# Layer norms of a cross-attention and feed-forward kernel: small columns on GpSimd, rows written by ScalarE

**Profile.** The page is one execution under the profiler, slowest core; times in us unless marked ns, Lnnn a source line. Parts: engine busy times, 40 slices in busy tenths (PEclk is TensorE's granted clock), DMA queues, the critical chain, the costliest instruction groups (busy, mean ns, idle before and its releaser), DMA issues.

```text
span 898.8 us, 27292 instructions
## 1 busy us (share of the span) xinstructions
PE 817.1 (91%) x9024; PEld 766.9 (85%) x9024; DVE 781.8 (87%) x1358; ACT 461.5 (51%) x839; POOL 503.6 (56%) x490
## 2 busy tenths in 40 slices
PE   4577999999999999999999999999999999999886
PEld 3467998889888888988888899888889988889886
DVE  6856999999999999999999999999999999998663
ACT  4233555565545556554555555456555544655442
POOL 5444576655556666555666655566565556655230
PEclk9677999999999999999999999999999999999999
DMA  7443444443334444334444433344443334434110
GB/s 244 132 132 97 139 137 127 138 145 110 116 123 135 125 136 145 111 117 120 135 125 136 147 113 115 118 135 125 136 148 114 115 117 134 125 107 121 48 49 24
DMA packets 106494, 110.41 MB, mean 123 GB/s; under 512 B 13664, under 2 KB 93408, under 8 KB 106208
## 3 DMA queue, kind: packets, MB, share of 16 engines
q1 hardware_dynamic: 103200, 109.23, 40.6%
q10 hardware_dynamic: 3264, 0.79, 0.4%
HBM read 32.91 MB, written 8.39 MB: 46 GB/s over the span
## 4 chain that ended last, share of the span: by engine, by line
PE 70%; DVE 14%; issue 6%; ACT 3%; DMA 1%; POOL 1%; DVEq 1%; ACTq 0%; POOLq 0%; SPq 0%
PE bank_A L693 23%; PE bank_B L693 16%; PE scores L707 12%; PE bank_C L693 10%; DVE hid_lo L570 6%; PE attn_ps L744 5%; DVE minus_max L550 4%; PE bank_C L754 2%; PE bank_A L754 1%; ACT hid L434 1%; DVE max_parts L555 1%; ACT hid_hi L441 1%; DMA q_rows<-max_rows 1%; PE attn_ps L725 1%; DMA denom<-attn_raw 1%
## 5 line engine op out<-in xcount | busy, mean ns | idle before, releaser
L419 ACT ACTIVATE probs<-scores 128x1024 f32<-128x1024 f32 x128 | 127.2, 1021 | 122.6 <-PE scores L707 122.6
L550 DVE TENSOR_REDUCE minus_max<-scores 128x8 f32<-128x1024 f32 x128 | 150.4, 1215 | 17.0 <-PE scores L707 16.2
L693 PE MATMUL bank_A<-w_hi,hid_lo 128*128 128x256 f32 x512 | 150.5, 294 | 8.8 <-DVE hid_lo L570 8.7
L570 DVE TENSOR_TENSOR hid_lo<-hid,hid_hi 128x512 fp32r<-128x512 f32 x128 | 143.4, 1155 | 9.2 <-ACT hid_hi L441 9.1
L693 PE MATMUL bank_A<-w_lo,hid_hi 128*128 128x256 f32 x512 | 143.0, 279 | 0.0
L693 PE MATMUL bank_A<-w_hi,hid_hi 128*128 128x256 f32 x512 | 142.9, 279 | 0.0
L337 POOL TENSOR_TENSOR q_rest<-q_rest,q_parts 128x512 f32<-128x512 f32 x32 | 37.4, 1170 | 185.1 <-ACT q_parts L460 185.1
L608 DVE RECIPROCAL denom<-denom 128x256 f32<-128x256 f32 x64 | 111.0, 1737 | 3.7 <-DMA denom<-attn_raw 3.7
L693 PEld LDWEIGHTS bank_A<-w_hi,hid_lo 128*128 128x128 f32 x512 | 96.1, 188 | 14.5 <-ACT hid L434 10.9
L693 PEld LDWEIGHTS bank_A<-w_lo,hid_hi 128*128 128x128 f32 x512 | 96.4, 188 | 0.0
L693 PEld LDWEIGHTS bank_A<-w_hi,hid_hi 128*128 128x128 f32 x512 | 96.0, 188 | 0.0
(11 more groups left out here) (115 smaller groups left out, 2550.5 us busy)
## 6 DMA issues: line engine op xcount, KB each, us to landing
q_rows<-q_parts SPq DMA_DIRECT2D x192, 128.0 KB, 2.4
k_rows<-k_parts SPq DMA_DIRECT2D x192, 128.0 KB
x_in<-in_x SPq DMA_DIRECT2D x32, 256.0 KB, 2.7
ctx_in<-in_ctx_t SPq DMA_DIRECT2D x32, 256.0 KB, 2.9
x_res<-in_x SPq DMA_DIRECT2D x32, 256.0 KB, 2.7
numer<-attn_raw SPq DMA_DIRECT2D x32, 256.0 KB, 2.4
denom<-attn_raw SPq DMA_DIRECT2D x32, 256.0 KB, 2.4
out<-x_bias SPq DMA_DIRECT2D x32, 256.0 KB, 2.2
```

The source lines that it names most:

```text
L419: nc.scalar.activation(probs[:, half * 8:half * 8 + 8, :], scores[half][:, :, :], ACT.Exp, scale=SCORE_SCALE).then_inc(probs_done, 1)
L550: nc.vector.tensor_reduce(minus_max[:, half * 8:half * 8 + 8], scores[half][:, :, :], axis=AX.X, op=ALU.max, negate=True).then_inc(max_don ...
L570: nc.vector.tensor_tensor(hid_lo[:, 2 * i:2 * i + 2, :], hid[i % 3][:, :, :], hid_hi[:, 2 * i:2 * i + 2, :].bitcast(fp32), ALU.subtract).t ...
L693: ins = nc.tensor.matmul(out_ap, lhs(a, k), rhs(b, k), start=first and n == 0, stop=last and n == len(runs) - 1)
```

**Timings so far.**

| what | value |
|---|---|
| median of three runs | 893.86 us |
| the profiled execution: its own time, its span | 900.64 us, 898.8 us |
| granted TensorE clock, mean | 0.973 |
| PE busy | 817.1 us, 91% |
| DVE busy | 781.8 us, 87% |
| POOL busy | 503.6 us, 56% |
| ACT busy | 461.5 us, 51% |
| DVE L544, rows of both norms | 32.0 us for xn, 26.0 us for x2n, 64 each |
| DVE L539, epsilon | 22.7 us for n_var, 5.4 us for c_var, 32 each |
| POOL L366 and L380, power | 34.9 us for n_rstd, 22.4 us for c_rstd, 32 each |
| ACT idle ahead of L419 (exponentials) | 122.6 us, waiting for PE scores |
| ACT idle ahead of L409 (max_rows) | 105.3 us, nearly all waiting for PE attn_ps |

**Reference program.**

```python
def layernorm(x):                      # eps = 1e-5, over the last axis
    return (x - mean(x)) / sqrt(var(x) + eps)

def xattn(values, keys, query, mask):
    v, k, q = values @ Wv + bv, keys @ Wk + bk, query @ Wq + bq      # 16 heads of 16
    energy = where(mask == 0, -1e20, einsum('nqhd,nkhd->nhqk', q, k))
    attn = softmax(energy / sqrt(16), axis=3)
    return einsum('nhqk,nkhd->nqhd', attn, v) @ Wo + bo

x = x + xattn(ctx, ctx, layernorm(x), mask)
x = x + relu(layernorm(x) @ W1 + b1) @ W2 + b2
```

**Patch.** GpSimd takes the epsilon, the power and a new shift, minus mean times rstd, on two columns. ScalarE writes the rows as rstd times x plus shift, the second norm's after xnT_hi and ahead of the first max_rows, the first norm's after the last hid_hi and ahead of the second pair of exponentials. VectorE keeps the statistics alone. Semaphores follow.

```diff
+            def rstd_and_shift(st, stage, mv, var, rstd, shift, ag, var_done, pow_done, shifted, used):
+                alone(pool, pool_passed, ag, st.count(stage, GB, GB))
+                alone(pool, pool_passed, used, st.count(stage, GB, 0))
+                nc.gpsimd.tensor_scalar(var[:, :], mv[:, :, 1], EPS, 1.0, ALU.add, ALU.mult).then_inc(var_done, 1)
+                alone(pool, pool_passed, var_done, st.count(stage, 1, 1))
+                nc.gpsimd.tensor_tensor(rstd[:, :], var[:, :], minus_half[:, :], ALU.pow).then_inc(pow_done, 1)
+                alone(pool, pool_passed, pow_done, st.count(stage, 1, 1))
+                for j in range(GB):
+                    nc.gpsimd.tensor_scalar(shift[:, j:j + 1], mv[:, j, 0:1], rstd[:, j:j + 1], -1.0, ALU.mult,
+                                            ALU.mult).then_inc(shifted, 1)
...
                 if st.has("N"):
-                    alone(pool, pool_passed, n_var_done, st.count("N", 1, 1))
-                    nc.gpsimd.tensor_tensor(n_rstd[:, :], n_var[:, :], minus_half[:, :], ALU.pow).then_inc(n_pow, 1)
+                    rstd_and_shift(st, "N", n_mv, n_var, n_rstd, n_shift, n_ag, n_var_done, n_pow, n_shifted, xn_done)
...
                 if st.has("C"):
-                    alone(pool, pool_passed, c_var_done, st.count("C", 1, 1))
-                    nc.gpsimd.tensor_tensor(c_rstd[:, :], c_var[:, :], minus_half[:, :], ALU.pow).then_inc(c_pow, 1)
+                    rstd_and_shift(st, "C", c_mv, c_var, c_rstd, c_shift, c_ag, c_var_done, c_pow, c_shifted, x2n_done)
+                    alone(pool, pool_passed, x2_done, st.count("C", 1, 1))
...
+                def normalise(stage, src, rstd, shift, shifted, dst, used, done):   # on ScalarE
+                    alone(act, act_passed, shifted, st.count(stage, GB, GB))
+                    alone(act, act_passed, used, st.count(stage, 1, 0))
+                    for j in range(GB):
+                        nc.scalar.activation(dst[:, j, :], src[:, j, :], ACT.Identity, bias=shift[:, j:j + 1],
+                                             scale=rstd[:, j:j + 1]).then_inc(done, 1)
...
                     transposed_hi("A", "xnT", xnT_mm, xnT_hi, xnT_hi_done, q_mm, st.count("A", 1, 0))
+                if st.has("G"):
+                    normalise("G", x2, c_rstd, c_shift, c_shifted, x2n, x2T_mm, x2n_done)
...
                     hidden_hi(3)
+                if st.has("N"):
+                    normalise("N", x_in[st.parity("N")], n_rstd, n_shift, n_shifted, xn, xnT_mm, xn_done)
...
-                def statistics(stage, src, stats, mv, var, bn, ag, var_done):
+                def statistics(stage, src, stats, mv, bn, ag, shifted):
                     for j in range(GB):
                         nc.vector.bn_stats(stats[:, j, :], src[:, j, :]).then_inc(bn, 1)
+                    alone(dve, dve_passed, shifted, st.count(stage, GB, 0))
+                    alone(dve, dve_passed, bn, st.count(stage, GB, GB))
                     for j in range(GB):
-                        alone(dve, dve_passed, bn, st.count(stage, GB, GB))
                         nc.vector.bn_aggr(mv[:, j, :], stats[:, j, :]).then_inc(ag, 1)
-                    dve.wait_ge(ag, st.count(stage, GB, GB))
-                    nc.vector.tensor_scalar_add(var[:, :], mv[:, :, 1], EPS).then_inc(var_done, 1)
-
-                def normalise(stage, src, mv, rstd, pow_done, dst, done):
-                    alone(dve, dve_passed, pow_done, st.count(stage, 1, 1))
-                    for j in range(GB):
-                        nc.vector.tensor_scalar(dst[:, j, :], src[:, j, :], mv[:, j, 0:1], rstd[:, j:j + 1],
-                                                ALU.subtract, ALU.mult).then_inc(done, 1)
...
-                if st.has("G"):
-                    alone(dve, dve_passed, x2T_mm, st.count("G", 1, 0))
-                    normalise("G", x2, c_mv, c_rstd, c_pow, x2n, x2n_done)
...
-                if st.has("N"):
-                    alone(dve, dve_passed, xnT_mm, st.count("N", 1, 0))
-                    normalise("N", x_in[st.parity("N")], n_mv, n_rstd, n_pow, xn, xn_done)
...
+                    alone(dve, dve_passed, x2n_done, st.count("C", GB, 0))
                     nc.vector.tensor_tensor(x2[:, :, :], BANK_OF["o"][:, :, :], x_res[:, :, :], ALU.add).then_inc(x2_done, 1)
```

More of the change, by code:

```diff
@@ L122, in build @@
         n_stats, n_mv = sb("n_stats", [P, GB, 6]), sb("n_mv", [P, GB, 2])
-        n_var, n_rstd = sb("n_var", [P, GB]), sb("n_rstd", [P, GB])
+        n_var, n_rstd, n_shift = sb("n_var", [P, GB]), sb("n_rstd", [P, GB]), sb("n_shift", [P, GB])
         xn = sb("xn", [P, GB, E])
@@ L148, in build @@
         c_stats, c_mv = sb("c_stats", [P, GB, 6]), sb("c_mv", [P, GB, 2])
-        c_var, c_rstd = sb("c_var", [P, GB]), sb("c_rstd", [P, GB])
+        c_var, c_rstd, c_shift = sb("c_var", [P, GB]), sb("c_rstd", [P, GB]), sb("c_shift", [P, GB])
         x2n = sb("x2n", [P, GB, E])
@@ L170, in build @@
         res_loaded, out_stored = sem("res_loaded"), [sem("out_stored0"), sem("out_stored1")]
-        n_bn, n_ag, n_var_done, n_pow = sem("n_bn"), sem("n_ag"), sem("n_var_done"), sem("n_pow")
+        n_bn, n_ag, n_var_done = sem("n_bn"), sem("n_ag"), sem("n_var_done")
+        n_pow, n_shifted = sem("n_pow"), sem("n_shifted")
         xn_done, xnT_mm, xnT_hi_done, xnT_lo_done = sem("xn_done"), sem("xnT_mm"), sem("xnT_hi_done"), sem("xnT_lo_done")
@@ L187, in build @@
         res_bias, x2_done, x2_bias_done = sem("res_bias"), sem("x2_done"), sem("x2_bias_done")
-        c_bn, c_ag, c_var_done, c_pow = sem("c_bn"), sem("c_ag"), sem("c_var_done"), sem("c_pow")
+        c_bn, c_ag, c_var_done = sem("c_bn"), sem("c_ag"), sem("c_var_done")
+        c_pow, c_shifted = sem("c_pow"), sem("c_shifted")
         x2n_done, x2T_mm, x2T_hi_done, x2T_lo_done = sem("x2n_done"), sem("x2T_mm"), sem("x2T_hi_done"), sem("x2T_lo_done")
@@ L653, in run_step @@
                     alone(dve, dve_passed, x_loaded[par], st.count_alternate("N", 16, 16))
-                    statistics("N", x_in[par], n_stats, n_mv, n_var, n_bn, n_ag, n_var_done)
+                    statistics("N", x_in[par], n_stats, n_mv, n_bn, n_ag, n_shifted)
                 if st.has("B"):
@@ L671, in run_step @@
                     alone(dve, dve_passed, x2_bias_done, st.count("C", 1, 0))
+                    alone(dve, dve_passed, x2n_done, st.count("C", GB, 0))
                     nc.vector.tensor_tensor(x2[:, :, :], BANK_OF["o"][:, :, :], x_res[:, :, :], ALU.add).then_inc(x2_done, 1)
                     alone(dve, dve_passed, x2_done, st.count("C", 1, 1))
-                    statistics("C", x2, c_stats, c_mv, c_var, c_bn, c_ag, c_var_done)
+                    statistics("C", x2, c_stats, c_mv, c_bn, c_ag, c_shifted)
                 if st.k == 0:
```

**Predicted.** It took TensorE to bound the kernel, with one regular stall of about 1 us a step; 0.2 of 0.5 us counted per step, 32 x 0.2 = 6.4 us, gave 887 us, between 873 and 901.

**Effect.** Slower: a run takes 2.6% more time than it did.

The changed kernel takes 918.3 us (median of four runs, 917.91 to 919.82) against 893.96 us: ratio 1.0264, 95% interval 1.0225 to 1.0303. It is 24 us slower, although VectorE is busy for 72.7 us less.

The account below looks back on a forecast made before the run.

Parts of the forecast that it names:

- only TensorE's waits count: Whole step: TensorE is busy in nearly all of about 26 us, so only time taken from its one regular stall counts.
- rows on ScalarE cost nothing: Rows of both norms: ScalarE gets them where it idles anyway (122.6 and 105.3 us), so moving them costs nothing.
- small VectorE operations are held until GpSimd is through with a long one: Both maxima: n_var and the casts seem held until GpSimd's k_rest, numer or x_res ends, read from nearly equal end times.
- 0.2 us per step would be gained at the second maxima by taking n_var away: Second maxima: they can start about 0.5 us sooner without n_var (0.78 us); 0.2 us counted, 32 x 0.2 = 6.4 us.
- The hoped-for slip ahead of numer: Second maxima: the cast, asking at about 406.6 when numer starts, would end with it or slip in just ahead.
- this stall: Second maxima: TensorE's one regular stall, about 1 us a step, 33.7 us in all, where transposed maxima wait for max_parts.
- the later x_res would be made good by earlier statistics: Stage C's norm: against x_res's 0.6 us delay, x2 and its statistics come sooner on VectorE without the rows; no size given.
- The danger: First maxima: stage C's longer norm delays x_res and the held cast by 0.6 us; some 0.5 us per step lost, 910 us.

**Why the prediction was wrong.**

The main cause: the second norm's longer block on GpSimd pushes the addition of x_res, 1.3 us long, onto VectorE's four small operations that split the first row maxima of each step (a cast, max_rest and two more). One of them is held until it ends, TensorE gets the maxima late, and xnT_lo too (the low part of the rows for the projection of q), and new waits of 0.5 us per step appear. With all work of the change in place, and only x_res made to start behind these operations, the kernel took 899.97 us against 897.72 (ratio 1.0028) instead of 1.0264.

- **That only TensorE's waits count: right.** VectorE's busy time fell from 781.8 to 709.1 us and bought nothing.
- **That rows on ScalarE cost nothing: right, as far as the runs can tell.** With the first norm changed alone the kernel took 900.72 us against 897.72, and the 0.33% are no more than what two unused tiles cost without any other change (0.59%, 0.35 to 0.83). In one step of the changed kernel, x2n runs on ScalarE from 425.33 to 426.41 us, well before the max_rows at 428.25 us.
- **That small VectorE operations are held until GpSimd is through with a long one: right.** It was read from ends that agree within 0.04 us, and it is what made the kernel slower. By the Trainium skill (SBUF — State Buffer, "Who interferes with whom"), VectorE and GpSimd share a pair of SBUF ports, and a VectorE operation that takes the shared ports, one with two inputs in SBUF or a cast in a mode that uses both pairs, is blocked for the whole of a GpSimd instruction that reads SBUF and was there first, while one with a single SBUF input outside those modes is not. The trace agrees: the cast and max_rest (two SBUF inputs) stretch from below 0.3 to 1.2 us, and xnT_lo, with one input in PSUM, keeps 0.69 us while x_res runs.
- **That 0.2 us per step would be gained at the second maxima by taking n_var away: wrong, in the changed kernel it was nothing.** The cast asked sooner (0.12 us after GpSimd had started numer, the 1.3 us multiplication that normalises the attention output, instead of 0.49) and still ended with numer. TensorE's idle time there is 0.87 us against 1.04 before, but two unused tiles in the kernel before, without any other change, give 0.84 us: that is slower matmuls that fill the wait. The hoped-for slip ahead of numer did come, in 19 of 32 steps, once the changed kernel had its tiles in their old places: 0.72 us. But this stall was not TensorE's only regular one: it also waits for the low part of the hidden layer, 0.25 us per step before, and that wait then grew to 0.53 us.
- **That the later x_res would be made good by earlier statistics: this step failed, and it decided the sign.** The danger itself was named, with 0.6 us of delay and 910 us; the sum counted nothing for it. Two terms were mis-sized. The block from the end of c_mv to x_bias grew by 1.03 us (medians of 22 steps, 1.05 to 2.08 us), not by 0.6, an estimate for which no row was named: in one step the two shift operations take 0.51 us, and the hand-overs between operations 0.76 us together where they took 0.21. And c_mv ended only 0.17 us sooner in the step (counted from x2T_lo, as x_res below), since x2 has to wait for TensorE's o product: VectorE now idles 50.1 us ahead of it, 32 times, where it was 4.3 us, 4 times. So x_res starts 0.87 us later. Two such column operations on GpSimd, put into the kernel before without any of the change, delay x_res by 0.73 us and cost 16 us (913.96 against 897.72); some 2 us of these may be their tile's, by an estimate from TensorE's busy time, 818.9 us against 817.1.
- **Not foreseen: two new tiles of 32 bytes changed the pace of the matmuls**, from 116.8 to 119.3 ns from start to start. In the kernel before, two unused tiles in these places cost 0.6% (901.03 against 895.62 us). With the old placement the changed kernel's ratio is 1.0236 rather than 1.0264; the intervals overlap, so the share of placement in the 24 us is small and not settled to the microsecond.

The range ended at 901 us, below the 910 us of the danger that it named, because the earlier statistics were set against the delay without a size. The cast already ended with x_res before, and 0.87 us more put the forecast on the wrong side.

**What to carry to other kernels.**

Before small operations move to an engine off the critical path, list what stands behind them in that engine's queue, and which short operations of VectorE on the path would then lie under GpSimd's long ones; here the moved work itself cost nothing that the runs could tell from placement, its successors did. A long GpSimd operation with slack can be tied to the end of the short VectorE operations: one wait more gave back nearly the whole loss. The changed kernel with both that wait and the old placement was not run, so whether the change then gains anything stays open. Count a chain of dependent GpSimd operations on a column by its hand-overs, and keep new small tiles behind the large ones, so that a comparison isn't mixed with a change of placement.

**What the runs showed of the hardware.**

- Of a chain of short VectorE operations, the first may slip in between two GpSimd operations (the cast ended at 425.71 us, x_bias at 425.68), and the next is then held by the second (max_rest, 1.22 us). Asking 0.37 us sooner gained nothing where the cast still came 0.12 us behind the start of numer; where it came 0.09 us ahead, it took 0.17 us and max_rest was held for 1.21 us instead.
- In the second norm a column with two operands per partition costs GpSimd 0.27 us (c_shift, 128x1), two columns with constants 0.19 us (c_var) and a power 0.71 us, with 0.18 to 0.21 us between dependent ones. In the first norm the same operations took 0.27, 0.49 and 0.91 us on average.
- The start address of the tiles changes TensorE's pace: 116.8 against 119.3 ns per matmul with 256 columns of float32r at the same granted clock of 1.00, with no instruction changed. In the kernel with two small GpSimd operations more, where only the tiles behind the second norm moved, by 32 bytes, it was 117.5 ns: the products that read x2T, which moved, went from 115.2 to 118.2 ns, and the projections of the context, whose tiles stayed, from 117.0 to 116.5. Which operand does it, and by what rule, was not tried and stays open.
